# The scores of a local-attention tile in two blocks of 64 matmuls instead of four of 32

### Which function is being tuned?

```python
def attn_layer(x, Wqkv, qs, ksc, Wo):           # b, 1024, 128
    q, k, v = split(x @ Wqkv)                   # 16 heads of 64
    q, k = l2norm(q) * qs, l2norm(k) * ksc      # then rotary tables on both
    out = local_attention(q, k, v)              # windows of 32 queries
    return out @ Wo

def local_attention(q, k, v):                   # each window sees its own and the previous 32 keys
    sim = einsum('bhwie,bhwje->bhwij', bq, bk2) * QK_SCALE
    sim = where(mask, -finfo.max, sim)
    attn = softmax(sim, -1)
    return einsum('bhwij,bhwje->bhwie', attn, bv2)

def ffn_layer(x, g, bln, W1, b1, W2, b2):       # (a, gate) = split(layernorm(x) @ W1 + b1)
    return a * gelu(gate, approximate=False) @ W2 + b2
```

### What was edited?

It acts on TensorE's queue alone. The second part of the scores stands directly behind the first, ahead of the turn of the normed tile and the second turn of k. The third part stands behind the gate, directly ahead of the fourth. Every instruction is the same.

```diff
                     if tile(s - 1):
                         scores(s - 1, 0)
+                        scores(s - 1, 1)
                     if tile(s - 4):
                         turn_normed(s - 4)
                     if tile(s - 1):
                         turn_k(s - 1, 1)
-                        scores(s - 1, 1)
                     if tile(s):
                         project_q(s, 0)
                     if tile(s - 3):
                         turn_values(s - 3, 0)
-                    if tile(s - 1):
-                        scores(s - 1, 2)
                     if tile(s - 4):
                         gate(s - 4)
                     if tile(s - 1):
+                        scores(s - 1, 2)
                         scores(s - 1, 3)
                     if tile(s - 4):
                         linear(s - 4)
```

### Where does the old version spend its time?

How to read it: one execution, slowest core, us unless ns; L and a number is a source line. 1 busy time by engine, 2 the same in 40 slices (tenths; PEclk the granted TensorE clock), 3 DMA queues, 4 the chain that set the end, 5 groups by cost and what they waited for, 6 DMA issues and landing times.

```text
span 652.1 us, 26117 instructions; the slowest of 8 cores (646.2 to 652.1 us)
## 1 busy us (share of the span) xinstructions
PE 579.8 (89%) x10715; PEld 458.4 (70%) x10721; DVE 519.0 (80%) x1104; ACT 503.6 (77%) x1121; POOL 467.6 (72%) x303
## 2 busy tenths in 40 slices
PE   3156678999999999999999999999999999999773
PEld 1035456677787888777777878887777777887662
DVE  6986557988888888889888888888898878889533
ACT  2513377778999988999889999889997889988710
POOL 2033778887798887788877988877888787787201
PEclk9758788999999999999999999999999999999976
DMA  7110333222333423332523324233325221212200
GB/s 235 52 32 15 95 90 100 68 69 69 102 83 91 126 54 101 95 101 70 137 68 102 85 85 129 54 101 94 100 71 137 67 62 42 61 50 60 72 8 14
DMA packets 42020, 52.96 MB, mean 81 GB/s; under 512 B 11312, under 2 KB 23472, under 8 KB 41904
## 3 DMA queue, kind: packets, MB, share of 16 engines
q1 hardware_dynamic: 40656, 50.64, 29.0%
q10 hardware_dynamic: 1248, 0.66, 0.4%
HBM read 19.30 MB, written 0.33 MB: 30 GB/s over the span
## 4 chain that ended last, share of the span: by engine, by line
PE 74%; POOL 7%; DVE 4%; issue 2%; ACT 2%; DMA 1%; POOLq 0%; DVEq 0%; ACTq 0%
PE bank L1091 19%; PE bank L1034 19%; PE bank L1139 9%; PE bank L1151 8%; PE sim L1128 7%; PE bank L1069 6%; PE bank L1167 3%; POOL rot_k L671 2%; POOL rot_k L667 1%; POOL rn L728 1%; PE bank L1146 1%; POOL rot_k L738 1%; PE sim L1116 1%; PE bank L1176 1%; PE bank L1175 1%
## 5 line engine op out<-in xcount | busy, mean ns | idle before, releaser
L728 POOL TENSOR_TENSOR rn<-ss,neghalf 128x16 f32<-128x16 f32 x60 | 174.3, 2904 | 36.4 <-DVE ss L875 34.8
L832 ACT ACTIVATE prob<-sim,off,qsc 128x64 f32<-128x64 f32 x480 | 145.1, 440 | 1.0 <-DVE off L899 0.5
L667 POOL TENSOR_TENSOR rot_k<-k_tok,tab 128x1024 f32<-128x1024 f32 x30 | 71.2, 2374 | 52.7 <-DVE k_tok L885 52.7
L873 DVE TENSOR_REDUCE ss<-sq 128x16 f32<-128x1024 f32 x60 | 73.1, 1219 | 33.0 <-ACT sq L796 28.0
L1091 PE MATMUL bank<-w_hi,xs_hi 128*128 128x512 f32 x180 | 87.7, 487 | 8.0 <-ACT sq L788 3.6
L671 POOL TENSOR_TENSOR rot_k<-k_tok,tab 128x512 f32<-128x512 f32 x60 | 75.7, 1287 | 0.0
L1091 PE MATMUL bank<-w_hi,xs_lo 128*128 128x512 f32 x180 | 74.5, 414 | 0.0
L1091 PE MATMUL bank<-w_lo,xs_hi 128*128 128x512 f32 x180 | 72.9, 405 | 0.0
L738 POOL TENSOR_TENSOR rot_k<-rot_k 128x1024 f32<-128x1024 f32 x30 | 70.9, 2365 | 2.4
L1034 PE MATMUL bank<-turn_sb,rot_q 128*128 128x128 f32 x480 | 63.3, 276 | 0.6 <-DVE oT L920 0.6
L1139 PE MATMUL bank<-wo_sb,oT 128*128 128x128 f32 x480 | 62.4, 283 | 0.9 <-issue 0.9
(11 more groups left out here) (154 smaller groups left out, 1307.1 us busy)
## 6 DMA issues: line engine op xcount, KB each, us to landing
v_win<-v_tok SPq DMA_DIRECT2D x180, 128.0 KB, 2.6
w_whole<-wqkv SPq DMA_DIRECT2D x18, 512.0 KB, 4.9
v_win<-v_tok SPq DMA_DIRECT2D x108, 64.0 KB, 2.1
wo_sb<-wo SPq DMA_DIRECT2D x6, 512.0 KB, 5.6
w_sb<-w SPq DMA_DIRECT2D x6, 384.0 KB, 5.9
w_sb<-w2b SPq DMA_DIRECT2D x6, 192.0 KB, 5.9
x<-x SPq DMA_DIRECT2D x30, 31.8 KB
qk_sb<-qk_rows SPq DMA_DIRECT2D x6, 128.0 KB, 5.1
```

The source lines that it names most:

```text
L667: eng.tensor_tensor(heads(dst[:, 0, :]), heads(src), tab[:, b, n, t, :].unsqueeze(1).to_broadcast([P, m, DH]), ALU.mult)
L728: nc.gpsimd.tensor_tensor(rn[:, w, :], ss[:, w, :], neghalf[:], ALU.pow).then_inc(rn_ready[w], 1)
L832: i = nc.scalar.activation(prob[:, h, :], sim[:, h % 2, (h // 2) * KEYS:(h // 2 + 1) * KEYS], ACT.Exp, bias=off[:, h:h + 1], scale=qsc[:, ...
L873: nc.vector.tensor_reduce(ss[:, w, :], heads(sq[:]), AX, ALU.add).then_inc(ss_ready[w], 1)
```

### How fast was the old version?

| | |
|---|---|
| time, median of 3 runs | 653.97 us (652.64 to 701.63) |
| profiled execution, its own time | 653.96 us |
| its span, slowest core | 652.1 us |
| spans of the 8 cores | 646.2 to 652.1 us |
| mean granted TensorE clock, 8 cores | 0.945 to 0.953 |
| TensorE matmuls busy | 579.8 us (89%) |
| TensorE weight loads busy | 458.4 us (70%) |
| VectorE busy | 519.0 us (80%) |
| ScalarE busy | 503.6 us (77%) |
| GpSimd busy | 467.6 us (72%) |
| chain that ended last, by engine | TensorE 74%, GpSimd 7%, VectorE 4% |
| scores, 3840 matmuls (L1128) | 55.1 us busy |
| turns of the halves of q, k, values, probabilities (L1034) | 19% of the chain |

### What was predicted before the run?

TensorE was taken to bound the kernel; two fewer entries into small-matmul blocks at 0.14 us each give 0.28 us a tile, times 30 tiles 8.4 us, so 653.97 - 8.4 = 645.6 us, range 641.5 to 651 us.

### What happened to the run time?

The edit saved 0.88% of the run time.

| | before | after |
|---|---|---|
| time, median of 4 runs | 653.31 us | 647.20 us (645.98 to 647.70) |
| ratio to before, 95% interval | | 0.9912 [0.9895, 0.9929] |
| span of the profiled execution, slowest core | 652.1 us | 645.9 us |
| spans of the 8 cores | 646.2 to 652.1 us | 641.0 to 645.9 us |
| TensorE matmuls busy | 579.8 us | 573.2 us |

The kernel is 0.9% faster, 653.31 - 647.20 = 6.1 us. One run of before, 701.63 us, was disturbed and is not in the ratio.

A forecast was written before the change was run, and what follows sets the result against it.

The forecast's parts named there:

- TensorE bounds the kernel where the change acts: In an 18 us stretch TensorE is busy all 18.00 us at full clock, so a shorter queue should shorten the step.
- The price: Turn of k: 0.53 us before scores, 0.39 before a projection; 0.14 us per entry, two entries fewer, 0.28 us a tile.
- nothing for leaving a block: TensorE's score blocks: a block lasts 0.38 us, joining two counted as nothing; only entries into blocks were priced.
- 30 tiles times the gain: Whole kernel: 30 x 0.28 = 8.4 us saved, all reaching the end because other engines wait for TensorE and have slack.
- the slack in a step without the split: VectorE idle 0.23 us for the last score; GpSimd's last sum for k ends 0.63 us before its reader, the turn.
- The other side: Gate and second turn of k wait for ScalarE, half a microsecond a tile against 0.28, giving 660.6 us; no separate chance.

### Why the prediction held, and where it was off

**The main cause: four blocks of scores had four pairs of edges in TensorE's queue, now there are two.** An edge is a change between full 128-row matmuls and the small ones of the scores. In steps that TensorE sets, the queue went from 17.85 to 17.49 us, and the kernel from 653.31 to 647.20 us. With only the first pair of parts joined the step was 17.66 us. With four blocks kept apart, but in other places, the stretch of TensorE's queue from the mask ahead of the scores to the second projection of q was just as long (5.42 us against 5.45, and 5.08 with two blocks), so the number of blocks does it, not the order. The Trainium skill, "TensorEngine Tiling (Array Packing)", section "Key Properties", says that a change of tiling mode drains TensorE. The trace agrees in that each pair of edges costs time, 0.18 us here; it does not show a drain as such.

**That TensorE bounds the kernel where the change acts, since it was busy for 18.00 of 18 us in one stretch.** Right for that stretch, but too coarse. It was taken for all steps. In two steps of five, in the layers that prepare weights for a next one, GpSimd and VectorE wait for each other in a ring of 17.9 us (17.91 us from one rotation of k to the next in the kernel before), beside TensorE's 17.85.

**The price: 0.14 us for each entry into a block of scores, two entries fewer, 0.28 us a step, and nothing for leaving a block.** The entries were right. On core 3 in the step of tile 16 the turn of k that stood ahead of scores gave 0.18 us (0.53 to 0.35) and the turn of the values 0.09 (0.53 to 0.44), 0.27 together. What was put at nothing is the other edge, in the operation behind a block: the gate gave 0.11 us (0.87 to 0.76), the projection and its neighbours 0.03. Joining was not free either: a block of 64 takes 0.79 us where two of 32 took 0.76, 0.06 us for both. That is 0.27 + 0.14 - 0.06 = 0.35 us; the median step gained 0.36.

**30 tiles times the gain, 8.4 us, and all of it reaches the end because the other engines have slack.** This is the step that failed. The 24 steps of tiles 4 to 27 could have given 24 x 0.36 = 8.6 us. Summed as medians over the cores, 16 of them gave 5.65 us. The eight steps of tiles 7, 8, 12, 13, 17, 18, 22, 23 gave nothing: seven of them together moved by -0.06 us, and that of tile 8 grew by 0.94 us. In a layer that prepares the next one's weights, GpSimd computes their low parts (the weight split, 2.37 us a time) in three rounds in a row (tiles 6, 7, 8 and so on by fives). The first of the three kept its gain or nearly so (tiles 6 and 16 took 17.49 us), as the ring still had slack to use up; these eight steps are the second and third. The first four steps gave 0.4 us, where the pipeline fills and TensorE does not bind, and the last one 0.2 us. The sum is 5.65 + 0.06 - 0.94 + 0.4 + 0.2 = 5.4 us on a median core, where the kernel's measured gain is 6.1 us. The prediction had checked the slack in a step without the split (VectorE idle for 0.23 us, GpSimd 0.63 us ahead of its reader). Cutting the split to 64 of 1024 columns in the kernel after brought all eight steps to 17.5 us and the kernel to 645.27 us; the same cut in the kernel before brought nothing (ratio 1.0016 [0.9999, 1.0034]). Thinning VectorE's rotary tables instead, work that stands in other steps, left these steps as they were (647.14 us).

So 8.4 us were forecast and 6.1 us came. That the number lay so near is in part luck: a step gained more than was priced (0.36 us against 0.28), and fewer steps gained than were counted.

**What was not foreseen: gaps in the supply of instructions.** The 0.94 us of tile 8 are this, as far as the trace shows: the two cores without a gap took 17.89 and 17.91 us there, the six with one 18.25 to 21.26. TensorE on core 2 of the kernel after:

```profile
223.35 0.77 PE L1128 MATMUL sim<-kT,qT 64*32 64x64 f32 x55
226.06 0.32 PE L1128 MATMUL sim<-kT,qT 64*32 64x64 f32 x9 [1.93 <-issue]
...
226.92 0.78 PE L1091 MATMUL bank<-w_hi,xs_hi 128*128 128x512 f32 x1
227.49 0.63 PE L1091 MATMUL bank<-w_lo,xs_hi 128*128 128x512 f32 x1
```

It stops inside a block of scores, 1.93 us, and no semaphore holds it. But a packet of its instruction queue, started at 223.57, has landed at 224.77, and TensorE goes on 1.29 us later, at 226.06. All 12 stops over 0.25 us between the steps of tiles 3 and 28 of the kernel after end 1.22 to 1.50 us behind such a landing. Six of eight cores had such gaps, of 0.27 to 1.93 us each, in that step, one of eight before (0.63 us). With all 128 scores in one block the gaps came to 12.6 us a core, each over 0.25 us ended 1.19 to 1.63 us behind a landing, and the kernel took 666.35 us. A longer dense block saves edges and risks this.

**The other side, waits for ScalarE at the gate and the second turn of k, which would have made it 660.6 us.** They did not come: from the turn of the values on, the gate starts when the turn is through (0.43 us), and the part of the scores that reads the second half of kT starts without a wait. With one block of 128 such waits did come, since there nothing filled the time between. A later last score made a kernel slower too: four blocks kept apart, the last one 0.67 us later, with the same queue, took 661.24 us.

### What carries over to other kernels?

When a trace has steps of several kinds, check the slack of the other engines in each kind before you multiply a gain by all steps; measure the ring of the second-slowest engines, from one start of an operation to its next: in the kernel before it was 17.91 us beside TensorE's 17.85, while GpSimd's busy share was 72%. Joining small-tile matmuls pays for each pair of edges removed, but keep the last result that others wait for early, and look for "issue" gaps before making dense runs of small matmuls longer; the packets of the instruction queue in the trace say whether they are gaps of supply.

### What did the runs show of the hardware?

- TensorE runs out of instructions in dense runs of 64x32 matmuls: with blocks of 32 the gaps came to 0.2 us a core, with two blocks of 64 to 0.9 us, with one of 64 and two of 32 to 2.0 us, with one of 128 to 12.6 us (8 to 14 gaps over 0.25 us on each core, up to 2.4 us). Each is the mean of one profiled execution; the difference of 0.9 and 2.0 us says little.
- These gaps end 1.2 to 1.6 us behind the landing of a 16 KB packet of the instruction queue q8, 91 of 91 with the block of 128 and 12 of 12 in the kernel after.
- Such a gap can cost more than itself. After the 1.93 us on core 2 the granted clock was 0.59 over 4 us, most of it at the lower of its two levels, 1.2 GHz instead of 2.4, and the projection matmul at 226.92 took 227.49 - 226.92 = 0.57 us instead of 0.32. Ahead of the gap TensorE had been busy without a break at 1.00. The windows of core 2 show it (columns: stretch in us, then busy time by engine, PEclk, DMA share, GB/s):

```profile
215.00:224.00 9.00, 9.00 (x116) 7.20 (x111) 7.40 (x17) 8.75 (x24) 8.84 (x7) 1.00 0.52 138
224.00:226.00 2.00, 0.13 (x14) 0.00 (x0) 1.36 (x2) 0.51 (x2) 2.00 (x2) 1.00 0.77 167
226.00:230.00 4.00, 3.94 (x25) 3.46 (x25) 1.97 (x5) 2.34 (x3) 3.42 (x2) 0.59 0.66 165
```

  The step of that core took 21.26 us, 3.4 us more than 17.85, with 1.93 us of gap in it. The DMA engines were at their busiest of the stretch while TensorE stood, 0.77, but the instruction packet took 1.20 us, not much over the kernel's median of 1.08. Why it was not there in time stays open. A gap of 1.09 us on core 6 of the same kernel left the clock at 1.00, and so did one of 1.93 us on core 7 of the kernel with only the first pair joined.
- A VectorE operation on 128x16 elements (the clamp, 60 of them on core 3 of the kernel after) took 0.17 us at the least and 0.34 to 2.34 us in 33 cases. Each of the 33 ended 0.03 or 0.04 us after a GpSimd operation that had started before it.
